# Windowed attention on TensorE in smaller tiles: scores in eight tiles over two banks, values in four

## The chip, the cores and the metric

One Trainium2 chip, eight cores. Each core runs the same program on its own sequence of 512 tokens; nothing is exchanged. The time is the device time of the slowest core in microseconds. TensorE, VectorE, ScalarE and GpSimd compute, SyncE (SP) issues the DMA transfers.

## What is computed

For each of 8 sequences (512 tokens, 128 features) two branches are multiplied. One is a chunked attention (8 heads of 16, chunks of 12 tokens, relative positions); its work is spread thinly through the other. The other is six layers of a windowed attention and a feed-forward part. Of that layer this case touches the middle:

```python
qkv = x @ Wqkv                      # 16 heads of 64
q = l2norm(q) * qs; k = l2norm(k) * ksc
q, k = rotary(q), rotary(k)
# windows of 32 tokens; each looks at itself and the window before (64 keys)
sim = einsum('bhwie,bhwje->bhwij', bq, bk2) * 8
sim = where(mask, -inf, sim)        # mask: (i < j) | (i > j + 32) | no key
attn = softmax(sim)
out = einsum('bhwij,bhwje->bhwie', attn, bv2)
x = x + ffn(layernorm(out @ Wo))    # with the residual of attention too
```

The result is out = hidden + chunked(hidden) * silu(layers(hidden)) in outline, in f32.

## The kernel before

The work of a layer is cut into units: a block of 128 tokens (4 per layer, `tb`) and a half of the heads (8 heads, `hf`), 48 units in six layers. Unit `u` enters in slot `u`, and each slot does one step of several units: the projections of unit `slot`, the turning (transposing) of normalised queries and keys of unit `slot - 1`, the scores of `slot - 2`, the turning of the softmax weights and the values of `slot - 3`. `attention_out` copies the finished heads of `slot - 4`. The output projection, the centring, the variance and the feed-forward part of a block come in the odd or the even slots only (`OUT_SLOT`, `NORM_SLOT`, `DOWN_SLOT`). The order on each engine is written out by hand, in `tensor`, `scalar`, `vector`, `gpsimd` and `sync`, with semaphores between them. On TensorE an even slot runs: query projection, variance, key and value projection, score mask, scores, turned weights, feed-forward, turned queries, turned keys, values. An odd slot runs: query and key projection, score mask, down projection, value projection, scores, turned weights, turned queries, output projection, a step of the chunked attention, values, centring, turned keys.

PSUM has eight banks; scores use bank `SC`, values bank `O`. TensorE first writes the mask into the scores' bank (L517, a bf16 matmul with the identity), then adds the scores (L327): per pair of heads and per window one matmul. The stationary operand is `qT`, 128 rows by 64 columns, in which the two heads of the pair lie apart with zeros between them, so that 32 queries of two heads give 64 columns; the moving operand is 64 keys. Two such matmuls stand side by side (`tile_position` (0, 0) and (0, 64)). An f32 matmul shows as two records in the profile. VectorE takes the maxima (L1080) and subtracts them (L1089), ScalarE takes the exponentials (L753), VectorE sums and inverts, GpSimd scales (L1335), TensorE turns the weights (L314). ScalarE copies the lower half of the partitions into `pt` (`weights_copied`, L703), VectorE the upper half (`weights_copied_on_vector`, L1071). Values (L341) are again matmuls of 128 rows (two windows of 64 keys one above the other, zeros in `pt` for the wrong one), 64 columns of `vnat` or of `vsh`, which holds the values moved by 32 tokens and is filled by DMA. ScalarE copies the heads to `oT` (L692); the output projection is L598.

The queries are put apart by two copies on ScalarE (`turned_queries`, L771). In odd slots ScalarE copies the turned queries of the unit before first (L771), then the turned keys (L780), the inverse norms, the squares of the keys (L843), and then the heads (L692); in even slots the heads come first. In even slots there are two loads of the function table (L878, L886), around the gates' gelu (L720), and then the exponentials (L753). The chunked attention has its own tiles of 64 rows by 32 columns (`bias_step`, L362; `chunk_scores`, L374) and of 64 columns (`chunk_values`, L385, two side by side). Its heads are gathered by VectorE (L1228) at the end of six of the slots.

Of the kernel before, what the change touches and what calls it, by code (L numbers as in the profile page):

```python
# [17 lines left out]
P = 128  # L18
# [79 lines left out]
def masks():  # L98

    p = np.arange(P)  # L100
    i, second = p % WIN, p // (2 * WIN)
# [4 lines left out]
    m[second == 0, 0, 0, 0:WIN] = NEG  # L106
    return m.reshape(P, 2, P)
# [56 lines left out]
def local_semaphores(sem):  # L164
# [5 lines left out]
             "lower_weights_copied upper_weights_copied heads_ready heads_copied stream_zero stream_lower "  # L170
# [11 lines left out]
def program(nc, t, sb, ps, cs, ts, out):  # L182
# [3 lines left out]
    maskb, identb, eps = sb("maskb", [P, 2, S], BF16), sb("identb", [P, P], BF16), sb("eps", [P, 1])  # L186
# [13 lines left out]
    vnat, vsh = sb("vnat", [P, 2, INNER]), sb("vsh", [P, 3, INNER])  # L200
    sq, prod, qs = sb("sq", [P, 2, S]), sb("rprod", [P, 2, 2, S]), sb("qs", [P, 2, 2, S])
    ssq, gs, rr = sb("ssq", [P, 16]), sb("gs", [P, 16]), sb("rr", [P, 16])

    qT = sb("qT", [P, 2, 4, 4, 2, WIN])
# [4 lines left out]
    pt = sb("pt", [P, 4, 2, 2, 2, WIN])  # L209
# [4 lines left out]
    sg, gated = sb("sg", [P, 2, P]), sb("gated", [P, 2, P])  # L214
# [6 lines left out]
    sT = sb("sT", [P, BT])  # L221
    stat, mv = sb("stat", [P, TB, 6]), sb("mv", [P, TB, 2])
# [36 lines left out]
    def shifts(n):  # L259

        return 16 * sum(1 + (unit(u)[1] < TB - 1) for u in range(n))
# [16 lines left out]
    def heads_apart(u, e):  # L278
        return qT[e * DH:(e + 1) * DH, u % 2].rearrange("p a w e i -> p (a w) e i")[:, :, e]

# [15 lines left out]

    def keys_apart(a):
        return pt[a * DH:(a + 1) * DH].rearrange("p g w e a i -> p (g w e) a i")[:, :, a]

    def tensor(pe):  # L300
# [16 lines left out]
        def scores(u):  # L317
# [284 lines left out]
        def window_values(slot):  # L602
            u = slot
            if has(u - 3):
                pe.wait_ge(ts["lower_weights_copied"], u - 3 + 1)
                pe.wait_ge(ts["upper_weights_copied"], u - 3 + 1)
# [3 lines left out]
                if u == 3:  # L610
                    pe.wait_ge(cs["keys_copied"], 1)
# [873 lines left out]
```

## Time and profile before

| | |
|---|---|
| time, median of 3 | 466.4 us (465.77 to 466.81) |
| time of the profiled execution | 463.92 us |
| its span, slowest core | 462.1 us (the eight: 458.1 to 462.1) |
| TensorE matmul / weight load busy | 432.3 us (94%) / 363.8 us (79%) |
| VectorE busy | 415.0 us (90%) |
| ScalarE busy | 392.2 us (85%) |
| GpSimd busy | 330.0 us (71%) |
| granted TensorE clock of the cores | 0.986 to 0.994 |
| DMA | 31.73 MB |

A record's duration on TensorE is a modelled one, and records overlap; the distance from the start of one block of records to the start of the next is what it takes. Times in rows are microseconds from the start of the span; L is the line of the kernel.

### The profile page before, as it was taken

Reading aid. Unit: us, or ns where it says so; the run is one execution under the profiler, and the core shown is the slowest. Engines: PE = TensorE matmul, PEld = TensorE weight load, DVE = VectorE, ACT = ScalarE, POOL = GpSimd, SP = SyncE. Lnnn points to the kernel's source line nnn. Section 1 sums busy time; section 2 is a strip of 40 time slices with the busy share of each in tenths; the row PEclk is TensorE's granted clock in tenths of the full one; section 3 lists DMA queues with packets and bytes.
Section 4 is the critical chain, followed back from the end, with each engine's and each line's share of the span. In section 5 each row is a group of like instructions: output and inputs, shape, how many; then the busy total and the mean of one; then the engine's idle time right before and its main releaser. Section 6 shows DMA issues by size and latency. Waiting matters only on the chain.

```text
span 462.1 us, 15177 instructions; the slowest of 8 cores (458.1 to 462.1 us)
## 1 busy us (share of the span) xinstructions
PE 432.3 (94%) x5826; PEld 363.8 (79%) x5826; DVE 415.0 (90%) x744; ACT 392.2 (85%) x834; POOL 330.0 (71%) x312
## 2 busy tenths in 40 slices
PE   2787999999999999999999999899999999999984
PEld 1466788888888888888888888788888878888873
DVE  4877999999999998999999999999999999999873
ACT  3468899889999989988988998879989978888864
POOL 4866988858877956977876888768788867467210
PEclk9998999999999999999999999999999999999997
DMA  6862100512120512220322120231311001310000
GB/s 164 264 200 77 42 24 20 162 48 70 56 60 21 160 49 69 56 58 18 113 96 70 56 58 19 62 126 40 107 43 34 26 25 30 117 44 22 17 7 18
DMA packets 15295, 31.73 MB, mean 69 GB/s; under 512 B 2220, under 2 KB 6264, under 8 KB 14584
## 3 DMA queue, kind: packets, MB, share of 16 engines
q1 hardware_dynamic: 15224, 30.76, 22.4%
q8 instruction: 48, 0.79, 0.7%
q14 instruction: 23, 0.19, 0.1%
HBM read 18.39 MB, written 0.56 MB: 41 GB/s over the span
## 4 chain that ended last, share of the span: by engine, by line
PE 56%; ACT 19%; DVE 15%; issue 7%; DMA 2%; SPq 0%; ACTq 0%; DVEq 0%
PE ps L314 9%; PE ps L327 7%; PE ps L341 6%; PE ps L302 6%; PE ps L598 6%; PE ps L304 5%; PE ps L303 5%; PE ps L351 4%; ACT qT L771 3%; DVE rprod L1165 3%; DVE ssq L1108 2%; PE ps L497 2%; ACT L878 2%; ACT sq L843 2%; ACT kT L780 2%
## 5 line engine op out<-in xcount | busy, mean ns | idle before, releaser
L1165 DVE TENSOR_TENSOR rprod<-ps,tab 128x1024 f32<-128x1024 f32 x96 | 117.0, 1220 | 11.9 <-PE ps L304 7.9
L1299 POOL TENSOR_TENSOR qs<-rprod 128x512 f32<-128x512 f32 x96 | 122.4, 1290 | 0.1
L1335 POOL TENSOR_TENSOR pr<-pr,rinv 128x512 f32<-128x512 f32 x48 | 50.1, 1043 | 99.8 <-DVE rinv L1103 99.8
L1315 POOL TENSOR_TENSOR qs<-qs,rr 128x512 f32<-128x512 f32 x96 | 98.1, 1043 | 5.5 <-ACT rr L761 5.0
L302 PE MATMUL ps<-wh,xl 128*128 128x512 f32 x144 | 66.8, 464 | 8.1 <-DVE cob L1228 3.6
L327 PEld LDWEIGHTS ps<-kT,qT 128*64 128x64 f32 x1536 | 49.5, 139 | 17.7 <-issue 14.2
L327 PE MATMUL ps<-kT,qT 128*64 128x64 f32 x1536 | 56.1, 227 | 3.5 <-ACT kT L780 3.4
L314 PE MATMUL ps<-con,qs 128*128 128x128 f32 x384 | 58.6, 276 | 0.4 <-DVE pt L1071 0.4
L1108 DVE TENSOR_REDUCE ssq<-sq 128x16 f32<-128x1024 f32 x48 | 58.3, 1214 | 0.7
L304 PE MATMUL ps<-wh,xh 128*128 128x512 f32 x144 | 58.2, 404 | 0.0
L303 PE MATMUL ps<-wl,xh 128*128 128x512 f32 x144 | 58.0, 403 | 0.0
L771 ACT COPY qT<-ps 64x512 f32<-64x512 f32 x96 | 55.5, 578 | 0.6
L341 PE MATMUL ps<-pt,vsh 128*64 128x64 f32 x768 | 49.8, 228 | 1.0 <-issue 0.9
L341 PE MATMUL ps<-pt,vnat 128*64 128x64 f32 x768 | 47.6, 222 | 0.0
L314 PEld LDWEIGHTS ps<-con,qs 128*128 128x128 f32 x384 | 45.3, 143 | 2.5 <-issue 0.7
L598 PE MATMUL ps<-oT,wo 128*128 128x128 f32 x384 | 47.0, 276 | 0.3 <-ACT oT L692 0.2
L341 PEld LDWEIGHTS ps<-pt,vsh 128*64 128x64 f32 x768 | 39.3, 137 | 9.3 <-issue 6.9
L598 PEld LDWEIGHTS ps<-oT,wo 128*128 128x128 f32 x384 | 44.8, 192 | 0.6 <-ACT oT L692 0.6
L351 PE MATMUL ps<-fn,w 128*128 128x128 f32 (+1 forms) x288 | 40.9, 281 | 1.6 <-DVE fn L1038 1.6
L302 PEld LDWEIGHTS ps<-wh,xl 128*128 128x128 f32 x144 | 27.8, 193 | 16.2 <-issue 8.4
L341 PEld LDWEIGHTS ps<-pt,vnat 128*64 128x64 f32 x768 | 39.4, 138 | 0.0
L703 ACT COPY pt<-ps 64x512 f32<-64x512 f32 x48 | 27.8, 580 | 12.3 <-PE ps L314 12.1
(134 smaller groups left out, 965.4 us busy)
## 6 DMA issues: line engine op xcount, KB each, us to landing
vsh<-vnat SPq DMA_DIRECT2D x48, 192.0 KB, 2.4
raw<-in_Wqkv SPq DMA_DIRECT2D x5, 1536.0 KB, 9.4
wo<-in_Wo SPq DMA_DIRECT2D x6, 512.0 KB, 3.6
vsh<-vnat SPq DMA_DIRECT2D x36, 64.0 KB, 2.2
w<-in_W SPq DMA_DIRECT2D x6, 341.0 KB, 3.3
raw<-in_Wqkv SPq DMA_DIRECT2D x6, 256.0 KB, 7.6
w<-in_W SPq DMA_DIRECT2D x6, 192.0 KB, 2.6
rot<-in_rotary SPq DMA_DIRECT2D x1, 704.0 KB, 8.6
```

Source lines behind the costliest of these rows:

```text
L302: nc.tensor.matmul(dst, al, bh, start=True, stop=False)
L303: nc.tensor.matmul(dst, ah, bl, start=False, stop=False)
L304: return nc.tensor.matmul(dst, ah, bh, start=False, stop=True)
L314: last = nc.tensor.transpose(ps[:, dst, m * P:(m + 1) * P], src[:, m * P:(m + 1) * P], ident)
L327: last = nc.tensor.matmul(ps[strip:strip + DH, SC, col:col + DH], qT[:, u % 2, hp, w], kT[:, hf, hp, tb * P + w * WIN:tb * P + w * WIN + D ...
L341: last = nc.tensor.matmul(ps[e * DH:(e + 1) * DH, O, hp * P:(hp + 1) * P] .rearrange("p (a w i) -> p a w i", a=2, w=2)[:, :, wlo, :], v[:, ...
L598: last = nc.tensor.matmul(ps[:, ff_bank(first), 0:P], wo[:, p, :], oT[:, p, :], start=(p == 0), stop=(p == HP - 1))
L771: last = nc.scalar.copy(heads_apart(u, e), ps[e * DH:(e + 1) * DH, T1, :] .rearrange("p (g i) -> p g i", i=WIN))
L1108: nc.vector.tensor_reduce(ssq[:], sq[:].rearrange("p a (h d) -> p (a h) d", d=DH), AX_X, ALU.add).then_inc(ts["squares_summed"], 1)
L1165: return nc.vector.tensor_tensor(prod[:, :, j, :].rearrange("p c (h d) -> p c h d", d=DH), ps[:, bank, :].rearrange("p (h d) -> p h d", d= ...
L1299: nc.gpsimd.tensor_tensor(qs[:, u % 2, j].rearrange("p (h s d) -> p h s d", s=2, d=HALF), prod[:, 0, j].rearrange("p (h s d) -> p h s d", ...
L1315: nc.gpsimd.tensor_tensor(q3, q3, rr[:, 8 * j:8 * j + 8].unsqueeze(2).broadcast_to([P, 8, DH]), ALU.mult).then_inc(ts["normed"], 1)
```

## The change

Scores: each matmul is one head and one window. The stationary operand is 64 rows (one head of the pair `e`) by 32 columns (the queries of one window), so eight tiles fill the array: row half `e`, column strip `w`. Row half `e` writes bank `SC + e`, so the scores take the first 256 columns of both banks, and their partitions are the tokens in order. The queries need not be put apart any more: one copy instead of two. The mask is written into both banks, by two matmuls of 256 columns. Values: each matmul is one head and one window, 64 rows (the 64 keys) by 64 columns, with 32 moving columns, in four tiles; row half `x` writes bank `SC + x`. A head's keys can lie in the other row half than its values, so four or five further DMA copies per unit swap row halves of the values (`vnx`, `vsx`). The turned weights are copied once, by ScalarE; VectorE's copy goes. The order changes in three places: the score mask waits for the copied heads of the unit before (`heads_copied`), values wait for `maxima_subtracted` of the unit whose scores are in the banks, and in odd slots `attention_out` stands ahead of `turned_keys`. `chunk_keys` moves from slot 2 to slot 1. Some memsets get smaller.

```diff
@@ scores
             for hp in range(4):
+                col = (2 * (hp % 2) + hp // 2) * DH
                 for w in range(4):
-                    strip = w % 2 * DH
-                    col = (hp * 2 + w // 2) * DH
-                    last = nc.tensor.matmul(
-                        ps[strip:strip + DH, SC, col:col + DH], qT[:, u % 2, hp, w],
-                        kT[:, hf, hp, tb * P + w * WIN:tb * P + w * WIN + DH],
-                        start=False, stop=True, skip_group_check=True, tile_position=(0, strip))
+                    for e in range(2):
+                        rows, strip = e * DH, w * WIN
+                        last = nc.tensor.matmul(
+                            ps[strip:strip + WIN, SC + e, col:col + DH],
+                            qT[rows:rows + DH, u % 2, hp, strip:strip + WIN],
+                            kT[rows:rows + DH, hf, hp, tb * P + strip:tb * P + strip + DH],
+                            start=False, stop=True, skip_group_check=True, tile_position=(rows, strip))
@@ values
-            for hp in range(4):
-                for wlo in range(2):
-                    for e in range(2):
-                        v = vnat[:, b % 2] if wlo else vsh[:, b % 3]
-                        h = hf * 8 + hp * 2 + e
-                        last = nc.tensor.matmul(
-                            ps[e * DH:(e + 1) * DH, O, hp * P:(hp + 1) * P]
-                            .rearrange("p (a w i) -> p a w i", a=2, w=2)[:, :, wlo, :],
-                            v[:, h * DH:(h + 1) * DH], pt[:, hp, wlo, e],
-                            start=True, stop=True, skip_group_check=True, tile_position=(0, e * DH))
+            for m in range(2):
+                for w in range(4):
+                    for x in range(2):
+                        for e in range(2):
+                            rows, own = x * DH, w // 2 == x
+                            if own:
+                                v, c = (vnat[:, b % 2] if w % 2 else vsh[:, b % 3]), hf * S + x * 2 * P
+                            else:
+                                v, c = (vnx[:, b % 2] if w % 2 else vsx[:, b % 3]), hf * 2 * P
+                            c += (2 * m + e) * DH
+                            col = m * P + w * WIN
+                            last = nc.tensor.matmul(
+                                ps[e * DH:(e + 1) * DH, SC + x, col:col + WIN],
+                                v[rows:rows + DH, c:c + DH], pt[rows:rows + DH, e, m, w * WIN:(w + 1) * WIN],
+                                start=True, stop=True, skip_group_check=True, tile_position=(rows, e * DH))
@@ score_masks
                 after(pe, "maxima_subtracted", u - 2)
+                after(pe, "heads_copied", u - 3)
@@
-                nc.tensor.matmul(ps[:, SC, :], identb[:], maskb[:, int(tb > 0), :], start=True, stop=False,
-                                 skip_group_check=True)
+                for bank in (SC, O):
+                    nc.tensor.matmul(ps[:, bank, 0:2 * P], identb[:], maskb[:, int(tb > 0), :], start=True,
+                                     stop=False, skip_group_check=True)
@@ window_values
                 after(pe, "heads_copied", u - 3)
+                after(pe, "maxima_subtracted", min(u - 2 + 1, NU))
@@ weights_copied
-            nc.scalar.copy(keys_apart(0), ps[0:DH, T0, :].rearrange("p (g i) -> p g i", i=WIN)).then_inc(
-                ts["lower_weights_copied"], 1)
+            nc.scalar.copy(pt[:].rearrange("p e m n -> p (e m n)"), ps[:, T0, :]).then_inc(
+                ts["turned_weights_copied"], 1)
@@ turned_queries
-            for e in range(2):
-                last = nc.scalar.copy(heads_apart(u, e), ps[e * DH:(e + 1) * DH, T1, :]
-                                      .rearrange("p (g i) -> p g i", i=WIN))
-            last.then_inc(ts["turned_queries_copied"], 1)
+            nc.scalar.copy(qT[:, u % 2].rearrange("p a n -> p (a n)"), ps[:, T1, :]).then_inc(
+                ts["turned_queries_copied"], 1)
@@ scalar, odd slots
                 turned_queries(act, u - 2)
+                attention_out(act, u)
             turned_keys(act, u - 2)
@@
-            if slot % 2 == 1:
-                attention_out(act, u)
@@ vector
             maxima(dve, u)
-            weights_copied_on_vector(dve, u)
             differences(dve, u)
@@ sync
+                lower, upper = slice(hf * S, hf * S + 2 * P), slice(hf * S + 2 * P, hf * S + S)
+                x = slice(hf * 2 * P, hf * 2 * P + 2 * P)
+                sp.dma_start(vnx[0:DH, b % 2, x], vnat[DH:P, b % 2, lower]).then_inc(ts["values_shifted"], 16)
+                sp.dma_start(vnx[DH:P, b % 2, x], vnat[0:DH, b % 2, upper]).then_inc(ts["values_shifted"], 16)
+                sp.dma_start(vsx[0:DH, b % 3, x], vnat[WIN:P - WIN, b % 2, lower]).then_inc(ts["values_shifted"], 16)
+                sp.dma_start(vsx[P - WIN:P, b % 3, x], vnat[0:WIN, b % 2, upper]).then_inc(ts["values_shifted"], 16)
+                if tb < TB - 1:
+                    sp.dma_start(vsx[DH:P - WIN, (b + 1) % 3, x], vnat[P - WIN:P, b % 2, upper]).then_inc(
                         ts["values_shifted"], 16)
```

## Rows read from the trace of the kernel before

**Rows 1.** Busy time of each engine in two stretches; columns as in the first line.
```profile
core 0: us, PE busy (x) PEld busy (x) DVE busy (x) ACT busy (x) POOL busy (x), PEclk, DMA share, GB/s
60.00:150.00 90.00, 90.00 (x1378) 75.68 (x1376) 83.58 (x152) 80.99 (x177) 70.36 (x66) 1.00 0.20 58
300.00:428.00 128.00, 126.77 (x1724) 108.70 (x1724) 122.04 (x216) 113.76 (x241) 94.11 (x87) 1.00 0.19 58
```

**Rows 2.** Timeline of TensorE over two slots: start, duration, line, records.
```profile
325.55 0.38 PE L448 MATMUL ps<-fq,con 128*128 128x128 f32 x2
...
327.49 1.15 PE L327 MATMUL ps<-kT,qT 128*64 128x64 f32 x32
328.57 0.66 PE L314 MATMUL ps<-con,pr 128*128 128x128 f32 x4
...
331.36 0.34 PE L341 MATMUL ps<-pt,vsh 128*64 128x64 f32 x4
...
332.44 0.50 PE L302 MATMUL ps<-wh,xl 128*128 128x512 f32 x1
...
333.94 0.39 PE L517 MATMUL ps<-maskb,identb 128*128 128x512 bf16 x1
...
339.50 0.80 PE L374 MATMUL ps<-q,kc 64*32 64x48 f32 x64
340.24 0.34 PE L341 MATMUL ps<-pt,vsh 128*64 128x64 f32 x4
...
343.04 0.39 PE L448 MATMUL ps<-fq,con 128*128 128x128 f32 x2
```

**Rows 3.** Timeline of TensorE around two other blocks of small tiles.
```profile
56.59 0.54 PE L362 MATMUL ps<-q,relp 64*32 64x48 f32 x32
57.06 0.34 PE L341 MATMUL ps<-pt,vsh 128*64 128x64 f32 x4
...
197.62 0.95 PE L385 MATMUL ps<-probs,vs 24*64 24x48 f32 x32
198.50 0.34 PE L341 MATMUL ps<-pt,vsh 128*64 128x64 f32 x4
```

**Rows 4.** Groups by line on VectorE: busy us, mean ns, idle before.
```profile
L1071 DVE COPY pt<-ps 64x512 f32<-64x512 f32 x48 | 33.3, 695 | 3.2 <-PE ps L314 1.8
L1089 DVE TENSOR_TENSOR pr<-ps,mx 128x512 f32<-128x512 f32 x48 | 33.2, 691 | 1.4
...
L1215 DVE TENSOR_TENSOR probs<-ps,bias 128x384 f32<-128x384 f32 x3 | 1.7, 558 | 0.1
```

**Rows 5.** Timeline of ScalarE from the even to the odd slot.
```profile
325.97 0.37 ACT L745 ACTIVATE fr<-ps,eps 128x128 f32<-128x128 f32 x1
...
332.21 0.63 ACT L753 ACTIVATE pr<-pr 128x512 f32<-128x512 f32 x1
332.75 1.16 ACT L771 COPY qT<-ps 64x512 f32<-64x512 f32 x2
...
335.26 0.58 ACT L692 COPY oT<-ps 128x512 f32<-128x512 f32 x1
```

**Rows 6.** Timeline at the start of slot 19.
```profile
173.92 0.62 ACT L753 ACTIVATE pr<-pr 128x512 f32<-128x512 f32 x1
...
174.81 0.39 PE L517 MATMUL ps<-maskb,identb 128*128 128x512 bf16 x1
```

**Rows 7.** Waits from 26 to 62 us: us in total, times, longest.
```profile
PE ps L327 <- ACT kT L780: 3.4, 2, 3.1
```

**Rows 8.** Waits of TensorE from 100 to 400 us.
```profile
PE ps L302 <- DVE cob L1228: 3.6, 6, 1.5
```

**Rows 9.** Timeline near the end.
```profile
435.79 0.39 PE L517 MATMUL ps<-maskb,identb 128*128 128x512 bf16 x1 [0.22 <-DVE pr L1089]
...
437.56 0.57 ACT L692 COPY oT<-ps 128x512 f32<-128x512 f32 x1
...
438.18 2.05 PE L598 MATMUL ps<-oT,wo 128*128 128x128 f32 x16
```

**Rows 10.** Issue of one transfer on the SP queue, and its landing (KB, us).
```profile
305.36 0.51 SPq L1425 DMA_DIRECT2D vsh<-vnat  x1
...
vsh<-vnat SPq DMA_DIRECT2D x48, 192.0 KB, 2.4
```

More of the change, by code:

```diff
@@ L100, in masks @@
     p = np.arange(P)
-    i, second = p % WIN, p // (2 * WIN)
+    i, first = p % WIN, p < WIN
     j = np.arange(2 * WIN)
@@ L105, in masks @@
     m = np.tile(m, (1, 2, 2, 1)).astype(np.float32)
-    m[second == 0, 0, 0, 0:WIN] = NEG
+    m[first, 0, :, 0:WIN] = NEG
     return m.reshape(P, 2, P)
@@ L200, in program @@
     vnat, vsh = sb("vnat", [P, 2, INNER]), sb("vsh", [P, 3, INNER])
+    vnx, vsx = sb("vnx", [P, 2, S]), sb("vsx", [P, 3, S])
     sq, prod, qs = sb("sq", [P, 2, S]), sb("rprod", [P, 2, 2, S]), sb("qs", [P, 2, 2, S])
     ssq, gs, rr = sb("ssq", [P, 16]), sb("gs", [P, 16]), sb("rr", [P, 16])
-    qT = sb("qT", [P, 2, 4, 4, 2, WIN])
+    qT = sb("qT", [P, 2, 4, P])
     kT = sb("kT", [P, 2, 4, WIN + S])
@@ L207, in program @@
     pr = sb("pr", [P, 2, S])
-    pt = sb("pt", [P, 4, 2, 2, 2, WIN])
+    pt = sb("pt", [P, 2, 2, P])
     oT = sb("oT", [P, HP, P])
@@ L221, in program @@
     sT = sb("sT", [P, BT])
+    zeros = sT[:, 0:D]
     stat, mv = sb("stat", [P, TB, 6]), sb("mv", [P, TB, 2])
@@ L259, in shifts, with scores_read @@
     def shifts(n):
-        return 16 * sum(1 + (unit(u)[1] < TB - 1) for u in range(n))
+        return 16 * sum(5 + 2 * (unit(u)[1] < TB - 1) for u in range(n))
+    def scores_read():
+        return ps[:, SC:O + 1, 0:2 * P].rearrange("p b (g n) -> p b g n", n=DH)
     def after(eng, name, count):
@@ L617, in turn_keys @@
                 pe.wait_ge(ts["normed"], 2 * (u - 1) + 2)
-                after(pe, "lower_weights_copied", u - 3 + 1)
-                after(pe, "upper_weights_copied", u - 3 + 1)
+                after(pe, "turned_weights_copied", u - 3 + 1)
                 turn(T0, qs[:, (u - 1) % 2, 1]).then_inc(ts["keys_turned"], 1)
@@ L691, in attention_out @@
             after(act, "attention_projected", b)
-            nc.scalar.copy(oT[:, hf * 4:hf * 4 + 4, :].rearrange("p a n -> p (a n)"),
-                           ps[:, O, :]).then_inc(ts["heads_copied"], 1)
+            nc.scalar.copy(oT[:, hf * 4:hf * 4 + 4, :].rearrange("p (x m) n -> p x (m n)", x=2),
+                           ps[:, SC:O + 1, 0:2 * P]).then_inc(ts["heads_copied"], 1)
     def weights_copied(act, u):
@@ L895, in scalar @@
                     nc.scalar.copy(vtok.rearrange("p t d -> p (t d)"), ps[:, SC, :]).then_inc(cs["values_copied"], 1)
+                    chunk_keys(act)
                 biases_copied(act, slot)
@@ L1062, in gated_up @@
             last.then_inc(ts["hidden_ready"], 1)
-    def weights_copied_on_vector(dve, u):
-        if has(u - 3):
-            dve.wait_ge(ts["weights_turned"], u - 3 + 1)
-            after(dve, "heads_ready", u - 3)
-            if u == 3:
-                dve.wait_ge(ts["zeros_set"], 4)
-                dve.wait_ge(cs["zeros_stored"], 16 * 2)
-            nc.vector.tensor_copy(keys_apart(1),
-                                  ps[DH:, T0, :].rearrange("p (g i) -> p g i", i=WIN)).then_inc(
-                                      ts["upper_weights_copied"], 1)
     def maxima(dve, u):
-        s3 = ps[:, SC, :].rearrange("p (g n) -> p g n", n=DH)
         if has(u - 2):
             dve.wait_ge(ts["scores_ready"], u - 2 + 1)
-            nc.vector.tensor_reduce(mx[:], s3, AX_X, ALU.max).then_inc(ts["maxima_ready"], 1)
+            nc.vector.tensor_reduce(mx[:].rearrange("p (b g) -> p b g", b=2), scores_read(), AX_X, ALU.max).then_inc(ts["maxima_ready"], 1)
     def differences(dve, u):
-        s3 = ps[:, SC, :].rearrange("p (g n) -> p g n", n=DH)
-        p3 = pr[:, u % 2].rearrange("p (g n) -> p g n", n=DH)
+        p4 = pr[:, u % 2].rearrange("p (b g n) -> p b g n", b=2, n=DH)
+        m3 = mx[:].rearrange("p (b g) -> p b g", b=2)
         if has(u - 2):
@@ L1282, in gpsimd @@
         nc.gpsimd.memset(kT[:, :, :, 0:WIN], 0.0).then_inc(ts["zeros_set"], 1)
-        nc.gpsimd.memset(vsh[:, 0, :], 0.0).then_inc(ts["zeros_set"], 1)
-        nc.gpsimd.memset(qT[:], 0.0).then_inc(ts["zeros_set"], 1)
-        nc.gpsimd.memset(pt[:], 0.0).then_inc(ts["zeros_set"], 1)
+        nc.gpsimd.memset(vsh[0:WIN, 0, :], 0.0).then_inc(ts["zeros_set"], 1)
+        nc.gpsimd.memset(vsx[:, 0, :], 0.0).then_inc(ts["zeros_set"], 1)
+        nc.gpsimd.memset(zeros, 0.0).then_inc(ts["zeros_set"], 1)
         def first_weights_left(part):
@@ L1421, in sync @@
                 if u == 0:
-                    sp.wait_ge(ts["zeros_set"], 2)
+                    sp.wait_ge(ts["zeros_set"], 3)
                 else:
```

35 lines of the change are left out of this document (10 added, 25 removed).

## The prediction

> **What bounds the kernel now.** I read the busy shares by stretch first. TensorE is busy for all 90.00 us of 60 to 150 us and for 126.77 of 128 us of 300 to 428 us; VectorE stands at 122.04 and ScalarE at 113.76 of the same 128 us [rows 1]. So TensorE sets the pace, but the two others follow within 5 to 13 us: any time given to TensorE lasts only until one of them is late. Since a busy TensorE is not one at its peak, the timeline tells more: the start of one block of instructions to the start of the next is its real price. Two slots (one block of 128 tokens, two groups of eight heads) go from the variance matmul at 325.55 us to that at 343.04 us. I cut them in two: the **even part**, from the variance matmul of the even slot (L448, 325.55) to the score mask of the odd slot (L517, 333.94), 8.39 us; the **odd part**, from there to the next variance matmul (343.04), 9.10 us [rows 2]. Slots 7 to 47 hold 21 such pairs. In both parts TensorE's blocks follow each other without a gap, so a cheaper block is worth its whole difference, if nothing else is late.
>
> **Scores and values on TensorE.** Scores now: 32 records, 327.49 to 328.57, 1.08 us. Values now: 32 records, 331.36 to 332.44, 1.08 us [rows 2]. Two matmuls stand side by side in either. After the change each has 64 records: scores in eight tiles of 64 rows by 32 columns with 64 moving columns, values in four tiles of 64 by 64 with 32 moving columns. What does a record cost there? The chunked attention runs already in eight 64 by 32 tiles: 64 records of 48 columns in 0.74 us (339.50 to 340.24) [rows 2], 32 records in 0.47 us (56.59 to 57.06) [rows 3]. The difference is 0.27 us for 32 records, 8.4 ns each, and a fixed 0.20 us for entering and leaving. *Scores*: if the 8.4 ns are the rate at which instructions go out, 0.20 + 64 x 0.0084 = 0.74 us; if they grow with the columns (64 for 48), 11.2 ns and 0.92 us. Between them I take 0.83: 0.25 us less per slot. *Values*: no row shows four tiles. Lower bound: columns halve, the rate of issue stays, 0.74 us. Upper bound: in the nearest 64-column-wide tiles, two side by side, 32 records took 0.88 us (197.62 to 198.50) [rows 3], that is 21 ns each after the fixed 0.20; if four tiles ran no better than those two, 0.20 + 64 x 0.021 = 1.54 us. The row in small tiles of half height is nearer, since the row halves are what is new: I take 0.82, 0.26 us less. Together 0.51 us less per slot. The two masks of 256 columns instead of one of 512 move the same columns; I price them at nothing extra, as they share one load pattern (a tenth of a us at worst, in the odd part only).
>
> The same rows meet a rule that speaks against the change. In tiles, 64 records left in 0.74 us, 11.6 ns from one to the next [rows 2]. The Trainium skill ("TensorEngine Tiling (Array Packing)", Instruction Overhead) puts some 60 cycles of overhead on each matmul and warns against taking the tiling out of a dimension that is already small, which is what values do (64 columns to 32). By it 64 records are 1.6 us at 2.4 GHz, not 0.74 to 0.92; this trace's eight-tile rows do not agree, its two-tile row (21 ns) nearly does.
>
> **VectorE and ScalarE.** VectorE loses the copy of the upper weights, 695 ns in each slot, which stands between maxima and differences [rows 4]. Its reads across two banks keep their length: an add over two banks took 558 ns for 384 columns, in line with 691 ns for 512 from one (estimate: 133 ns more for 128 columns) [rows 4]. ScalarE's two query copies (1.16 us) become one; a copy of 128 partitions by 512 took 0.58 us, like one of 64 [rows 5], so 0.58 us less, and its copy of the weights, now 128 partitions, costs the same. Both were hidden behind TensorE, so directly nothing, but VectorE gets 0.7 us per slot against TensorE's 0.51 and stays off the path.
>
> **The new wait.** Values now also write the scores' bank and scores the values' bank. So the score mask must wait until ScalarE has copied the heads of the slot before, and values until VectorE has subtracted the maxima. The second is harmless: VectorE finishes earlier by the copy it lost. In even slots the first is harmless too, since the heads are copied first in the slot. In odd slots it is not. ScalarE runs without a pause from 325.97 (L745, started by the variance matmul) through two table loads to the exponentials, which end at 332.84 [rows 5]. Behind them now come one query copy (0.59) and the heads (0.59): ready at 334.08 with 0.06 for handing over (estimate). The mask stood at 333.94 [rows 2, 5]. The even part is therefore ScalarE's, 0.14 us longer than before, however fast TensorE gets; the 0.51 us of that part are lost in the wait. Queued behind the mask on TensorE are the down projection, value projection and scores. In slots 19, 29 and 39 ScalarE has also done the chunked tanh and exponential: exponentials end at 174.54, the mask stood at 174.81 [rows 6], so 174.54 + 1.24 - 174.81 = 0.97 us. Sum: 18 x 0.14 + 3 x 0.97 = 5.4 us. The turned keys, copied behind the heads, come at the same time as before (0.58 saved, 0.58 put ahead).
>
> **Start, chunk slots, end.** At the start scores wait 3.4 us for ScalarE in two slots [rows 7]; a query copy less in each gives 0.5, 1.0 us in all. Six slots end with TensorE waiting for VectorE's chunk heads, 3.6 us [rows 8]; there VectorE's 0.7 counts, 0.2 more than TensorE's 0.51: 1.2 us. At the end the last score mask (435.79) must now wait for the heads copied at 437.56 + 0.57 = 438.13; today the output projection starts right then (438.18); after the change mask, scores and down projection (0.32 + 0.83 + 0.67) stand between [rows 9]: 1.8 us more.
>
> **Transfers.** The SP queue issues up to seven copies per slot instead of two, up to 256 KB more, in 1 KB rows. An issue takes 0.51 us and lands in 2.4 us [rows 10]: the last is there some 6 us after the values are copied, and they are read three slots (25 us) later. DMA is 19 to 20% busy [rows 1]. Hidden; without that cover values would wait some 6 us a slot (7 x 0.51 + 2.4). The smaller memsets lie ahead of a DMA that GpSimd awaits: nothing.
>
> **Sum.** Odd parts 21 x 0.51 = 10.7 less; even parts 5.4 more; chunk slots 1.2 less; start 1.0 less; end 1.8 more: 5.7 us less. The profiled execution took 463.92 us, so 458.2; its time lies 2.5 below the median of 466.4, to which the same difference gives **460.7 us**.
>
> **Rivals.**
> *Weights of the row halves aren't hidden (slower).* In eight tiles a tile got a record each 8 x 8.4 = 67 ns, although 48 columns cost 2 x 21 = 42 ns a tile in the two-tile row [rows 2, 3]. If the missing 25 ns are a load that stands open, it is a matter of tiles, and four tiles take 67 / 4 = 17 ns a record: values 1.28 us, 0.20 more than now. Then 0.05 is left of 0.51, and the sum is -1.0 + 5.4 - 1.2 - 1.0 + 1.8, 4 us more: 470.4. It decides from the point where the saving of a slot falls under 0.24 us (5.0 / 21), values above 1.09 us. Against it: two tiles hide a load of 64 columns. Chance 0.14.
> The Trainium skill ("TensorE: Matmul & The Clock Gate", LDWEIGHTS (loading the stationary operand)) gives a load its columns divided by 1.2 in ns, 53 for 64 columns; two loads and four tiles would be 26.7 ns a matmul, so values 1.05 us and the whole near 465.5. The two-tile row, a 64-column load per tile each 42 ns, is below that figure.
> *Row halves take turns (slower).* Scores then have four tiles, 0.93 + 0.20 = 1.13 us, values 1.08 (half the columns, twice the records). Nothing gained, 5.0 + 1.0 more: 472.4. Against it: at 48 columns four tiles can't reach 8.4 ns when two take 21 (that would be 10.5). Chance 0.09.
> *A floor per record (slower).* Values cost 1.54 us, 0.46 more, scores save 0.25: 0.21 more in either part, 42 x 0.21 = 8.8, with the long waits (3 x 0.76), start -1.0 and end +2.2: 12 more, 479. The Trainium skill's overhead rule, cited above, is this case. Chance 0.08.
> *The heads wait costs nothing*, because ScalarE finds its pause elsewhere: 42 x 0.51 less, -20.8 in sum: 445.6. Against it: ScalarE's chain has no idle entry. Chance 0.07.
> *The copies on the queue or another wait come late:* around 472, chance 0.10.
>
> **How the numbers follow.** The forecast has 0.52 and, with a saving of 0.3 to 0.7 us a slot, a range of its own of 457 to 465. The 8 in 10 range leaves out the free heads wait and the floor: 456.5 to 476. A change within 0.2% (0.9 us) is about what this kernel's timing can't tell from none. Of the forecast's 0.52 the smallest savings, 0.03, end within it; of the four slower rivals' 0.41, 0.04 (a load half hidden, say). Faster 0.49 + 0.07 = 0.56; same 0.07; slower 0.37.
>
> **What would show it.** The timeline after: scores block 0.74 to 0.92 us and values block 0.74 to 0.9 to the next start; in odd slots a TensorE wait of 0.5 to 0.7 us at the mask for ScalarE's oT copy, none in even slots; ScalarE unbroken from the variance to that copy; in slots 19, 29, 39 about 1.5 us; VectorE without L1071 and below 120 us per 128; no wait of values for transfers. Wrong it would be if the values block is above 1.1 us, or if odd parts shrink by less than 0.4 us.

## The result, and the profile after

| | before | after |
|---|---|---|
| time, median | 466.1 us (464.76 to 466.81, 4 runs) | 470.9 us (470.66 to 481.13, 4 runs) |
| ratio, 95% interval | | 1.010, 1.0075 to 1.0124 |
| profiled execution | 463.92 us | 470.66 us |
| TensorE matmul records | 5826 | 8946 |
| TensorE / VectorE / ScalarE busy | 432.3 / 415.0 / 392.2 us | 424.5 / 402.1 / 364.3 us |

The kernel became about 1% slower (the 481.13 is a disturbed run and is in no ratio). The forecast was 460.7 us and faster: the sign was wrong, and the time lies inside the range of 456.5 to 476. Every engine has less to do, and yet the slowest core takes longer.

The first view is the span and granted clock of each core. Before, the eight spans lay between 458.1 and 462.1 us.

```profile
core 0: 468.4 us, clock 0.972
core 1: 460.6 us, clock 0.982
core 2: 466.9 us, clock 0.983
core 3: 461.0 us, clock 0.985
core 4: 462.5 us, clock 0.994
core 5: 468.9 us, clock 0.983
core 6: 462.6 us, clock 0.990
core 7: 465.6 us, clock 0.979
```

The cores now differ by 8 us, on the same program with the same sizes of data. Something strikes them unequally, and the metric takes the slowest. The busy times of the two stretches, columns as in [rows 1]:

```profile
60.00:150.00 90.00, 87.81 (x2056) 72.99 (x2058) 81.08 (x144) 75.72 (x168) 70.78 (x66) 1.00 0.34 93
300.00:428.00 128.00, 124.50 (x2667) 105.17 (x2649) 118.84 (x203) 107.82 (x232) 94.70 (x88) 1.00 0.33 92
```

TensorE, which had been busy for 90.00 and 126.77 us of these [rows 1], is idle for 2 to 4 us in either. VectorE and ScalarE have room, as expected. The timeline of TensorE on core 5 over the two slots that answer to [rows 2]:

```profile
329.28 0.25 PE L350 MATMUL ps<-pt,vsh 64*64 64x32 f32 x2
...
330.34 0.49 PE L634 MATMUL ps<-X,con 128*128 128x128 f32 x2
...
331.81 0.39 PE L456 MATMUL ps<-fq,con 128*128 128x128 f32 x2
...
333.42 0.39 PE L528 MATMUL ps<-maskb,identb 128*128 128x256 bf16 x2
333.75 0.86 PE L329 MATMUL ps<-kT,qT 64*32 64x64 f32 x64
334.54 0.66 PE L315 MATMUL ps<-con,pr 128*128 128x128 f32 x4
...
340.21 0.38 PE L528 MATMUL ps<-maskb,identb 128*128 128x256 bf16 x2 [0.17 <-ACT oT L700]
...
349.06 0.38 PE L456 MATMUL ps<-fq,con 128*128 128x128 f32 x2
```

Scores take 0.79 us to the next start (333.75 to 334.54; before 1.08), values 1.06 (329.28 to 330.34; before 1.08) [rows 2]. The even part is 8.40 us (331.81 to 340.21; before 8.39), the odd part 8.85 (to 349.06; before 9.10). So an undisturbed pair of slots saves 0.24 us. ScalarE from the even to the odd slot, on the same core, answers to [rows 5]:

```profile
338.48 0.63 ACT L758 ACTIVATE pr<-pr 128x512 f32<-128x512 f32 x1
339.01 0.57 ACT L773 COPY qT<-ps 128x512 f32<-128x512 f32 x1
339.48 0.59 ACT L700 COPY oT<-ps 128x512 f32<-128x512 f32 x1
```

The heads end at 340.07 and the mask starts at 340.21. ScalarE sets this slot's mask, as forecast. And the waits of TensorE on core 5 from 100 to 400 us, as in [rows 8] (total, times, longest):

```profile
PE ps L315 <- issue: 4.0, 1, 4.0
PE ps L528 <- ACT oT L700: 3.8, 8, 1.0
PE ps L303 <- DVE cob L1215: 3.6, 5, 1.5
PE ps L609 <- issue: 1.0, 1, 1.0
PE ps L350 <- issue: 0.5, 1, 0.5
```

The first line was not among the steps of the prediction: one idle stretch of 4.0 us that no semaphore explains. The timeline shows it between the first and second of four transposes with one source and one destination:

```profile
231.54 0.86 PE L329 MATMUL ps<-kT,qT 64*32 64x64 f32 x64
232.33 0.33 PE L315 MATMUL ps<-con,pr 128*128 128x128 f32 x1
236.63 0.90 PE L315 MATMUL ps<-con,pr 128*128 128x128 f32 x3 [3.97 <-issue]
```

Nothing can be awaited there: the group's waits stand ahead of its first matmul. The DMA view of 222 to 237 us says what else was going on (queue: packets, MB, share of 16 engines; issues: KB each, us to landing):

```profile
q8 instruction: 2, 0.03, 0.9%
issues: line engine op xcount, KB each, median us to landing
raw<-in_Wqkv SPq DMA_DIRECT2D x1, 1536.0 KB, 11.2
```

The next layer's projection weights, 1.5 MB in one transfer issued at 225.82, were landing. In these 15 us two packets came on the queue that brings instructions. By the trace's DMA records they start at 222.0 and 233.9, 11.9 us apart, where the median in this kernel is 5.7; the stop ends 2.7 us after the second starts. That queue over the whole span, first before and then after the change:

```profile
q8 instruction: 48, 0.79, 0.7%
q8 instruction: 72, 1.18, 1.0%
```

With weight loads TensorE has 11652 records before and 17892 after, so the queue's bytes come to 66 to 68 a record in either (estimate): these are TensorE's instructions. And the busy times by 4 us, columns as in [rows 1]:

```profile
228.00:232.00 4.00, 3.86 (x71) 2.80 (x67) 3.92 (x7) 3.71 (x10) 3.06 (x4) 1.00 0.76 209
232.00:236.00 4.00, 0.65 (x33) 0.37 (x27) 3.48 (x4) 0.12 (x1) 3.37 (x3) 0.84 0.96 291
236.00:240.00 4.00, 3.37 (x16) 3.38 (x17) 0.00 (x0) 1.56 (x3) 0.00 (x0) 0.50 0.17 44
240.00:244.00 4.00, 4.00 (x82) 3.73 (x82) 2.14 (x5) 1.61 (x4) 0.00 (x0) 0.80 0.42 109
```

While TensorE stands, DMA is 96% busy. After it, the granted clock is 0.50, that is 1.2 GHz in place of 2.4, so the stop costs more than its 4 us: core 5 is 5.5 us behind the quickest core in that slot (26).

Two measures follow from this. **Stops**: idle time of TensorE put down to issue from 60 to 440 us, summed over a core's waits. **Slot distances**: score mask to score mask, the smallest over the cores for each slot; their sum is what the kernel would take between first and last mask if no core were struck, save where all are. (Cores 2 and 4 of the kernel before lack records of masks and are left out there.) The sum goes from 404.1 to 400.8 us; what core 5 takes beyond these smallest distances is 14.0 us, and the cores of before had 0.5 to 3.6 (core 0, the slowest: 3.0). The whole is then: 462.1 - 3.3 + (14.0 - 3.0) + 0.3 (first mask later) - 1.2 (end after the last mask) = 468.9 us, core 5's span.

### The profile page after: what moved, and what is told of

Its sections match the earlier page's. It is cut to its first block, busy times and chain, and to the rows that moved or that the text cites. A ratio compares the mean times of both kernels' runs of the same rounds, so it can differ in the third digit from the quotient of the medians.

```text
span 468.9 us, 21545 instructions; the slowest of 8 cores (460.6 to 468.9 us)
## 1 busy us (share of the span) xinstructions
PE 424.5 (91%) x8946; PEld 353.1 (75%) x8946; DVE 402.1 (86%) x696; ACT 364.3 (78%) x786; POOL 327.5 (70%) x312
## 4 chain that ended last, share of the span: by engine, by line
PE 52%; ACT 22%; DVE 15%; issue 8%; DMA 2%; SPq 0%; POOL 0%; ACTq 0%; DVEq 0%
PE ps L315 8%; PE ps L609 7%; PE ps L350 6%; PE ps L303 5%; PE ps L305 4%; PE ps L304 4%; PE ps L329 4%; ACT L886 4%; ACT L878 4%; PE ps L505 3%; DVE rprod L1153 3%; ACT gx L725 2%; ACT sq L845 2%; DVE ssq L1096 2%; PE ps L359 2%
## 5 line engine op out<-in xcount | busy, mean ns | idle before, releaser
L350 PE MATMUL ps<-pt,vsh 64*64 64x32 f32 x768 | 49.7, 223 | 1.4 <-DVE pr L1077 1.4
L609 PE MATMUL ps<-oT,wo 128*128 128x128 f32 x384 | 48.8, 281 | 1.5 <-issue 1.0
L350 PE MATMUL ps<-pt,vsx 64*64 64x32 f32 x768 | 48.7, 223 | 0.5 <-issue 0.5
L350 PE MATMUL ps<-pt,vnat 64*64 64x32 f32 x768 | 48.8, 221 | 0.2 <-issue 0.2
L609 PEld LDWEIGHTS ps<-oT,wo 128*128 128x128 f32 x384 | 46.5, 198 | 1.8 <-issue 1.2
L329 PEld LDWEIGHTS ps<-kT,qT 64*32 64x32 f32 x3072 | 33.6, 105 | 18.6 <-issue 15.6
L350 PE MATMUL ps<-pt,vnx 64*64 64x32 f32 x768 | 47.4, 221 | 0.0
L350 PEld LDWEIGHTS ps<-pt,vsh 64*64 64x64 f32 x768 | 38.9, 136 | 9.8 <-issue 7.1
L329 PE MATMUL ps<-kT,qT 64*32 64x64 f32 x3072 | 41.7, 224 | 4.7 <-ACT kT L781 2.6
L708 ACT COPY pt<-ps 128x512 f32<-128x512 f32 x48 | 28.2, 586 | 21.0 <-PE ps L315 20.8
```

Of the source, the lines that this page charges most:

```text
L329: last = nc.tensor.matmul(ps[strip:strip + WIN, SC + e, col:col + DH], qT[rows:rows + DH, u % 2, hp, strip:strip + WIN], kT[rows:rows + DH ...
L350: last = nc.tensor.matmul(ps[e * DH:(e + 1) * DH, SC + x, col:col + WIN], v[rows:rows + DH, c:c + DH], pt[rows:rows + DH, e, m, w * WIN:(w ...
L609: last = nc.tensor.matmul(ps[:, ff_bank(first), 0:P], wo[:, p, :], oT[:, p, :], start=(p == 0), stop=(p == HP - 1))
```

## Experiments

Stops in us per core, 0 to 7, from one profile of each kernel. Records missing from a trace can pass for a stop (e9 and e10 show 2.9 on the same cores 0 and 6 and 0.0 on the others), so small values on one core mean little. The last column is the ratio to the kernel before, with its interval. e7 and e8, each run once, stand with their question below.

| kernel | stops | mean | time us | ratio |
|---|---|---|---|---|
| before | 0.5 0.0 3.4 0.0 4.0 0.4 0.4 1.0 | 1.2 | 466.1 | |
| after | 7.9 2.8 8.1 4.3 5.9 7.6 6.1 5.9 | 6.1 | 470.9 | 1.010 (1.0075 to 1.0124) |
| e1 after, no swap copies | 2.7 5.0 2.7 6.0 2.7 5.6 6.2 3.1 | 4.3 | 470.4 | 1.011 (1.005 to 1.017) |
| e2 before, with the copies | 0.2 1.1 4.7 0.0 4.4 0.4 0.0 0.8 | 1.5 | 466.1 | 1.000 (0.997 to 1.003) |
| e3 after, load in six | 0.6 0.4 0.0 0.4 0.0 2.3 0.0 0.0 | 0.5 | 462.9 | 0.995 (0.991 to 0.998) |
| e4 after, heads first | 5.5 5.8 8.9 4.9 4.1 6.3 5.7 6.2 | 5.9 | 467.0 | 1.005 (1.001 to 1.009) |
| e5 e3 and e4 | 1.1 0.0 2.0 0.7 0.2 0.0 1.4 0.0 | 0.7 | **458.0** | 0.984 (0.979 to 0.988) |
| e6 before, load in six | 3.6 0.4 0.4 0.4 0.0 0.0 3.4 0.0 | 1.0 | 465.7 | 0.999 (0.996 to 1.003) |
| e9 before, records doubled | 2.9 0.0 0.0 0.0 0.0 0.0 2.9 0.0 | 0.7 | 543.3 | 1.168 (1.153 to 1.184) |
| e10 e9, load in six | 2.9 0.0 0.0 0.0 0.0 0.0 2.9 0.0 | 0.7 | 542.6 | 1.167 (1.151 to 1.182) |
| e11 before, four tiles | 5.8 0.9 3.7 1.1 2.4 1.6 4.5 2.6 | 2.8 | 466.9 | 1.002 (1.000 to 1.005) |
| e12 e11, load in six | 3.4 0.0 0.2 0.4 0.4 0.4 4.1 0.2 | 1.1 | 463.8 | 0.995 (0.991 to 0.998) |

Counting only stops of more than 0.8 us leaves the missing records out. The eight cores together then have 0 such stops before the change and 22 after it (44 us), 16 in e1, 3 in e2, 2 in e3, 22 in e4, 2 in e5, 5 in e11, and none in e6, e9, e10 and e12.

**Are the swap copies the cause?** e1 takes the copies out of the changed kernel; e2 puts them into the kernel before.

```diff
-                sp.dma_start(vnx[0:DH, b % 2, x], vnat[DH:P, b % 2, lower]).then_inc(...)
-                ...                                  (all vnx and vsx copies)
-                v, c = (vnx[:, b % 2] if w % 2 else vsx[:, b % 3]), hf * 2 * P
+                v, c = (vnat[:, b % 2] if w % 2 else vsh[:, b % 3]), hf * S + x * 2 * P
```

> The changed kernel without its four or five row-swap copies per unit; the values matmuls of the other row half read vnat or vsh in place of vnx or vsx, so those heads' values are not the right ones. Instruction count, tiles, banks and waits stay. Theory A (TensorE stops when its next 16 KB of instructions arrive late, because they queue behind the weight load and the swap copies): stops in slots 10, 18, 26 and 34 shrink to under half of the changed kernel's 14 us on the slowest core, time 462 to 466 us. Theory B (the number of instructions alone does it, whatever the transfers): stops stay, 469 to 472 us. Theory C (the wait of the odd slot's mask for the heads is what costs): no change, 470 to 471 us.

> The kernel before with the same four or five further copies per unit, into buffers that nobody reads; values wait for them too. Old tiles, old instruction count. Theory A in the form that traffic alone suffices: 470 us or more, stops behind the weight loads. Theory B or A in the form that both are needed: 466 to 468 us.

e1 470.4 us, e2 466.1 us. Theory A's 462 to 466 us for e1 did not come: the copies' 12.2 MB are not, by themselves, what makes the kernel slower. But they seem to add to the stops. The four profiles with the copies and the changed kernel's instruction count (after, e4, e7, e8) have a mean of 5.7 to 6.7 us and 22 or 23 stops over 0.8 us; e1, the only one without, has 4.3 us and 16, and e2 has 3 where the kernel before has none. What that is worth in time is below what these runs can tell.

**Is it the 1.5 MB load?** e3 cuts it in six of 256 KB, one a slot, each waiting for the one before; ScalarE's rounding of a part waits for that part. e6 does the same to the kernel before.

```diff
-                    sp.dma_start(raw[:], t["Wqkv"][l + 1]).then_inc(ts["projections_in"], 16)
+                    sp.wait_ge(ts["projections_in"], 16 * (6 * l + part))
+                    sp.dma_start(halves(raw, None, part), t["Wqkv"][l + 1, :, o:o + S]).then_inc(
+                        ts["projections_in"], 16)
```

> The changed kernel with the 1.5 MB load of the next layer's projections cut into six of 256 KB, one issued per slot in slots 0 to 5 of the layer, each waiting for the one before. Theory A: the 16 KB of instructions are no longer held up behind 1.5 MB; stops of the slowest core from 14 us to under 5, 461 to 465 us. Theory B or C: 470 to 471 us.

> The kernel before with its projections loaded in six transfers. If the load of 1.5 MB holds up instructions only at the changed kernel's doubled number, 465 to 466.5 us; if it costs the old kernel as well (stops of 3.0 to 3.6 us on its slowest cores), 463 to 464.5 us.

e3 462.9 us, 8 us below the changed kernel; e6 465.7, the same as before. So the stops take both, the load in one piece and the changed kernel. The waits of TensorE in e3 on its slowest core, 60 to 440 us:

```profile
PE ps L528 <- ACT oT L700: 6.5, 6, 2.0
PE ps L303 <- DVE cob L1215: 3.8, 6, 1.5
PE ps L304 <- issue: 1.2, 1, 1.2
PE ps L305 <- issue: 1.1, 1, 1.1
```

The 4.0 us stop is gone. With e3 the sum of the smallest slot distances is 398.6 us, 5.5 below the kernel before: this is what the change is worth to TensorE when instructions arrive in time. (In the changed kernel itself all eight cores stop in slots 10 and 26, so its smallest distances still hold 2 us of stops.)

**What does the heads wait cost?** e4 puts `attention_out` ahead of `turned_queries` in odd slots, e5 does that on top of e3.

```diff
-                turned_queries(act, u - 2)
                 attention_out(act, u)
+                turned_queries(act, u - 2)
```

> The changed kernel with the heads copied ahead of the turned queries in odd slots, 0.6 us earlier. Theory C: TensorE's wait at the odd mask (6.7 us over 12 in the profile) goes, 464 to 466 us. Theory A: only the undisturbed slots gain, up to 0.3 us in each of 21 odd ones, the stops stay: 466 to 470 us, and the longest chains still have stops behind the weight loads.

> The changed kernel with both edits: heads copied ahead of the turned queries in odd slots, and the next layer's projections loaded in six transfers of 256 KB. If the loss is the stops plus the odd slots' wait, the two gains add: undisturbed slots near 394 us in sum (400.8 in the changed kernel, 395.7 with heads first, 398.6 with six loads), stops under 6 us on the slowest core, time 457 to 460 us, faster than before by 1.3 to 2%. If they share one cause, 462 to 463 us, as with six loads alone.

In e4, even mask to odd mask is 6.46 us on core 1:

```profile
328.73 0.39 PE L456 MATMUL ps<-fq,con 128*128 128x128 f32 x2
330.35 0.39 PE L528 MATMUL ps<-maskb,identb 128*128 128x256 bf16 x2
336.81 0.39 PE L528 MATMUL ps<-maskb,identb 128*128 128x256 bf16 x2
```

In the changed kernel it is 6.79 (333.42 to 340.21), before 6.77. So the wait took back 0.33 us in each such slot, all that scores (0.29) and values (0.02) had gained. The smallest slot distances sum to 395.7 us, 5.1 below the changed kernel. Both together, e5, give 458.0 us, faster than both kernels. It still isn't at the sum of its slots: its cores span 446.0 to 456.2 us. The busy times on its slowest core around the end of slot 22, where TensorE awaits `X` from VectorE (0.6 us) and then the chunk heads (1.4 us):

```profile
188.00:192.00 4.00, 4.00 (x115) 3.79 (x93) 3.96 (x4) 2.95 (x7) 4.00 (x5) 1.00 0.51 167
192.00:196.00 4.00, 2.39 (x84) 1.89 (x76) 3.85 (x7) 2.31 (x5) 1.26 (x2) 0.83 0.39 101
196.00:200.00 4.00, 3.64 (x10) 3.00 (x11) 2.93 (x7) 1.39 (x5) 2.80 (x3) 0.50 0.17 53
200.00:204.00 4.00, 4.00 (x85) 2.98 (x84) 2.90 (x4) 3.73 (x7) 4.00 (x5) 0.82 0.23 65
```

TensorE is idle for 1.6 of 4 us and then runs at 0.50. Slots 22 and 32 cost this core 3.9 us each beyond the quickest core. That is the next thing to mend in e5; it was not tried.

**What sets the values block?** e7 moves 16 columns instead of 32, e8 loads 32 columns instead of 64. (Not in the cut below: the heads are copied with a scale of zero in both.)

```diff
# e7
-  ps[e * DH:(e + 1) * DH, SC + x, col:col + WIN], ..., pt[rows:rows + DH, e, m, w * WIN:(w + 1) * WIN],
+  ps[e * DH:(e + 1) * DH, SC + x, col:col + WIN // 2], ..., pt[rows:rows + DH, e, m, w * WIN:w * WIN + WIN // 2],
# e8
-  ps[e * DH:(e + 1) * DH, SC + x, col:col + WIN], v[rows:rows + DH, c:c + DH], ...
+  ps[e * DH:e * DH + WIN, SC + x, col:col + WIN], v[rows:rows + DH, c:c + WIN], ...
```

> The changed kernel with 16 moving columns in place of 32 in each matmul of values (half of the queries left out), and the heads copied with a scale of zero, so that attention's part is left out. If the 64 records of values (1.065 us a block) are bound by the stream of moving columns, the block falls to about 0.75 us; if by the weight loads of 64 columns, or by issue, it stays at 1.05 to 1.07 us.

> The changed kernel with 32 stationary columns in place of 64 in each matmul of values (half of each head's dimensions left out), and the heads copied with a scale of zero, so that attention's part is left out. If the block of values is bound by weight loads (54 ns a record in each of four tiles), it falls from 1.065 to 0.75 us; if by the stream or by a floor per record, it stays at 1.05 to 1.07 us.

TensorE's timeline, first e7, then e8:

```profile
333.72 0.23 PE L350 MATMUL ps<-pt,vsh 64*64 64x16 f32 x2
...
334.78 0.49 PE L634 MATMUL ps<-X,con 128*128 128x128 f32 x2
```

```profile
329.55 0.22 PE L350 MATMUL ps<-pt,vsh 64*32 64x32 f32 x2
...
330.24 0.49 PE L634 MATMUL ps<-X,con 128*128 128x128 f32 x2
```

Each was run once (475.9 and 471.5 us; only the block is read). Half the moving columns change nothing (1.06 us), half the stationary ones take a third off (0.69 us here, 0.72 in the median of the blocks). The weight load of 64 columns sets the block.

**Is the number of TensorE instructions the cause of the stops?** e9 splits each matmul of scores and of values in the kernel before by its moving columns; e10 adds the six loads.

```diff
-                    last = nc.tensor.matmul(ps[strip:strip + DH, SC, col:col + DH], qT[:, u % 2, hp, w], ...)
+                    for part in range(2):
+                        last = nc.tensor.matmul(ps[strip:strip + DH, SC, to:to + WIN], qT[:, u % 2, hp, w], ...)
                         ...                         (values alike, by `part` of `pt`)
```

> The kernel before with each matmul of scores and of values split in two by its moving columns (32 instead of 64), the stationary operand the same: the results are the same, and TensorE has as many instructions as the changed kernel, with none of its tiles in row halves, no shared banks and no new waits. Theory (TensorE's stops come from the number of its instructions, which are fetched while the 1.5 MB load of the next layer's projections is under way): the excess over the fastest core of each slot, 0.5 to 3.6 us in the kernel before, rises to 6 to 14 us on some cores, in slots 10, 18, 26 or 34, with a stop of some 2 to 4 us between two TensorE instructions that no semaphore parts. Rival (the stops belong to the row-half tiles or the two shared banks): the excess stays at 0.5 to 3.6 us and no slot shows a stop behind the load. Both: the two blocks grow, values to between 1.1 us (the moving columns set them) and 2.1 us (the loads do, 32 of 64 columns in each of two tiles), so the time is between 466 and 530 us.

> As the kernel before with split scores and values (e9), and the 1.5 MB load cut in six as in e3. Theory: the stops behind the load go; excess back to 0.5 to 4 us (8 at most, as in e3), and the time some 3 to 10 us below e9's. Rival: the same as e9 within 2 us.

No stop on any core beyond the 2.9 us of missing records, with nearly as many TensorE instructions as in the changed kernel: as stated, the theory fell. But the kernel takes 543 us, above the 530 expected at most, because both blocks came to the upper end, twice their length. TensorE in e9:

```profile
382.27 2.08 PE L329 MATMUL ps<-kT,qT 128*64 128x32 f32 x64 [0.16 <-issue]
384.27 0.66 PE L314 MATMUL ps<-con,pr 128*128 128x128 f32 x4
...
387.06 0.43 PE L344 MATMUL ps<-pt,vsh 128*64 128x32 f32 x8
...
389.07 0.50 PE L302 MATMUL ps<-wh,xl 128*128 128x512 f32 x1
```

Records of matmuls and weight loads go by at 33 per us over the span (8850 and 8898 in 541.7 us), against 38 in the changed kernel (2 x 8946 in 468.9) and 25 before. The theory was changed to one of the rate. e11 has the number of instructions of the changed kernel in blocks of the length of before: scores by head and window, 64 rows by 32 columns, in one bank; values with 32 of the 64 stationary columns each. e12 adds the six loads.

```diff
@@ scores
+                    for e in range(2):
+                        rows, own = e * DH, strip + e * WIN
+                        last = nc.tensor.matmul(
+                            ps[own:own + WIN, SC, col:col + DH], qT[rows:rows + DH, u % 2, hp, w, e],
+                            kT[rows:rows + DH, hf, hp, tb * P + w * WIN:tb * P + w * WIN + DH], ...)
@@ values
+                        for part in range(2):
+                            at = e * DH + part * WIN
+                            ... v[:, h * DH + part * WIN:h * DH + (part + 1) * WIN], pt[:, hp, wlo, e], ...
```

> The kernel before, with scores as one head and one window (64 rows by 32 columns, the four tiles of the row half's own strips, one bank as before, 64 moving columns) and values with 32 of the 64 stationary columns per matmul (128 rows by 32 columns, four strips side by side, 64 moving columns): the same results, 64 records a block in either, as many TensorE instructions as the changed kernel, but no shared banks, no new waits, no further copies and no rearranged partitions. e9 had that number in longer blocks (2.0 us) and no stops, so the number alone is not enough. Each tile takes a record of 64 moving columns as before, in four tiles instead of two, so I expect 0.8 to 1.1 us a block. Theory (TensorE stops when instructions go faster than they are fetched while the big load is under way): excess over the fastest core of a slot of 6 to 14 us on some cores, at slots 10, 18, 26 or 34, and the time 3 to 10 us above what the blocks give; 460 to 474 us. Rival (stops belong to something else in the changed kernel, its shared banks or its order): excess of 0.5 to 3.6 us as before, and the time as before or up to 10 us below it, as the blocks give.

> As e11, with the 1.5 MB load cut in six as in e3. Theory: the stops of e11 at slots 10, 18, 26 and 34 go and the time falls by 3 to 10 us against e11. Rival: the same as e11 within 2 us.

The blocks take 1.03 us each. e11's TensorE waits on core 2, 60 to 440 us:

```profile
PE ps L302 <- DVE cob L1232: 4.5, 6, 1.5
PE ps L314 <- issue: 2.4, 1, 2.4
PE ps L302 <- issue: 0.9, 1, 0.9
```

At 38 instructions per us the stops come back, in slots 10 and 18, behind the load, in a kernel with none of the changed kernel's banks, waits, copies or layout; with six loads core 2 has 0.2 us. In time, 466.9 against 463.8 us. Both parts of the changed theory hold in kind. In size they do not hold fully: e11 has 5 stops over 0.8 us and the changed kernel 22, at the same mean rate, and what e11's cores take beyond the smallest slot distances is 1.5 to 5.9 us where 6 to 14 were expected on some.

**Do the instruction packets come late?** The DMA records of the traces have each packet's start. In the changed kernel, over its eight cores, 21 of the 22 stops over 0.8 us end 2.2 to 2.8 us after a packet starts, the last one 3.5 us after. In 19 of the 22 that packet starts 8.3 to 12.3 us after the one before it, where the median is 5.7; the other three follow right behind such a late one. Of the 20 packets that start 9.7 us or more after the one before, 18 have a stop of 0.6 to 4.0 us behind them. In the kernel before, packets come late as well, up to 14.1 us apart, but there the median is 8.7, and no stop over 0.8 us follows. Cutting the load in six shortens the largest distance between packets on each core, from 9.8 to 12.3 us in the changed kernel to 8.1 to 9.6 in e3. So the stops are waits for instruction packets that the load delays, and the change made them show by using up a packet in two thirds of the time.

## Why the prediction was wrong

The steps against what was measured, by slots. The measured column is the difference of the smallest slot distances of e3 and the kernel before, which is the change without its stops. The stretch behind the last mask is added to it: the smallest over the cores is 24.5 us in e3 and 25.3 before.

| slots | predicted us | measured us |
|---|---|---|
| 3 to 6, start | -1.0 | -2.4 |
| odd 7 to 15 | 5 x 0.14 = +0.7 | -1.6 |
| odd 17 to 47 without the three | 13 x 0.14 = +1.8 | +0.1 |
| 19, 29, 39 | 3 x 0.97 = +2.9 | +2.5 |
| even 8 to 46 | 20 x -0.51 - 1.2 = -11.4 | -6.4 |
| 48, 49, end | -0.5 + 1.8 = +1.3 | +2.3 - 0.8 = +1.5 |
| sum | -5.7 | -6.3 |

- **The step that failed: "Transfers ... Hidden".** It looked at the time the copies need, and no wait for them shows. What wasn't priced is that TensorE's instructions arrive by the same DMA engines and can come late behind the 1.5 MB load. The page of the profile before shows their queue (48 packets, 72 after), and the number of records in the change was in the prediction's hands. Stops rose from a mean of 1.2 to 6.1 us a core, and the slowest core decides. e3 against the changed kernel gives their price in the metric: 8 us. Without it the kernel is at 462.9 us, 3 us faster than before, the way that was forecast if not by the 5.7. None of the rivals named this. "The copies on the queue or another wait come late" (around 472, 0.10) is nearest, but the wait is for no semaphore, and e1 keeps most of it without the copies. That "Weights of the row halves aren't hidden" gave 470.4 us, close to the measured 470.9, is chance: it wanted values at 1.28 us.
- **Values, 0.82 us: wrong, 1.06.** The rival's mechanism, weight loads that set the pace of four tiles, was right (e8), its price of 17 ns a record also nearly (1.06 / 64 = 16.6, fixed part included). The rival added 0.20 us on top and came to 1.28. The choice between two ends went to the eight-tile row "in small tiles of half height", but that row has loads of 32 columns. The width of the load mattered, not the rows: with 128 rows (e9) a tile takes 63 ns a record, with 64 rows 66 (1.06 x 4 / 64). The Trainium skill ("TensorE: Matmul & The Clock Gate", LDWEIGHTS (loading the stationary operand)) takes a load as its columns divided by 1.2 in ns, and the 1.05 us worked out from it ahead of the run agrees with the 1.06.
- **Scores, 0.83 us: right, 0.79.** 64 records of 64 columns in eight tiles take little more than the 48-column ones (0.74 [rows 2]). The overhead of some 60 cycles a matmul that the Trainium skill ("TensorEngine Tiling (Array Packing)", Instruction Overhead) states, taken for each record as in the prediction (1.6 us a block), is not borne out: 0.79 and 1.06 us, and in e8 0.69 us for 64 records of 32 columns by 32.
- **Slot saving 0.51 us: 0.31 at most.** Even slots 8 to 46 show it: 6.4 less instead of 11.4. The odd part shrinks by 0.25 us, under the 0.4 that the prediction named as a sign of being wrong. Put into its own sum, 0.31 gives 21 x 0.20 = 4.2 us more, 464.9: still faster, so this term alone did not turn the sign.
- **The heads wait: right in place and mechanism, 0.13 us too dear.** Even part 8.40 us in place of 8.53. ScalarE's successive copies start 0.47 us apart (339.01, 339.48) although each record lasts 0.57 to 0.59, and two of them were priced at their whole length. TensorE's wait at that mask is 0.17 us where 0.5 to 0.7 was named, as there was less saving to lose. In slots 19, 29 and 39 0.83 us came in place of 0.97. In slots 7 to 15 it doesn't bind: 7.40 to 7.09 us. With the loads in six, putting the heads first lowers the sum of the smallest slot distances by 6.3 us (398.6 in e3, 392.3 in e5): that is what the wait costs in all, as gains forgone.
- **Start: right in sign, short by half; end: 1.5 for 1.3, from other parts.** The last two masks each wait for the heads, not the last alone (1.43 and 1.20 us on core 1 of e3), and the stretch behind them gets 0.8 us shorter.
- **VectorE and ScalarE off the path:** right, 118.84 and 107.82 of 128 us.
- **A sum among the rivals:** the free heads wait comes by its own terms to 42 x 0.51 = 21.4 less and -0.4 for chunk slots, start and end, -21.8 and not -20.8. Nothing else hangs on it.

The undisturbed sum came out at -6.3 for -5.7 by luck, because the errors cancel: 5.0 us too much for the even slots, 5.8 too little for the start and the odd slots, 0.2 of cost too little for the end. Its nearness bears out none of its terms.

What stays open: why the changed kernel stops so much more than e11 at the same mean rate. The copies, which e11 lacks, are a part (22 stops over 0.8 us with them, 16 in e1), the rest is unexplained. The changed kernel's scores leave faster (64 records in 0.79 us, 1.03 in e11), which would fit a fetch that runs behind in bursts, but no run parts that from its banks or layout. Nor do the runs show by what the load holds the packets up.

## What to carry to other kernels

Count instructions as well as busy time: where a change raises an engine's number of them per us, look at idle time put down to issue and at what large transfer runs then, and cut that transfer into pieces, each waiting for the last. Price small tiles by the stationary columns per tile and the number of tiles side by side; where the load is narrow, by the moving columns too. Cost a chain on ScalarE by start-to-start distances. When cores that do the same work spread apart, compare slot by slot against the quickest core before explaining the mean.

## What the runs showed of the hardware

- A stop of TensorE of up to 4.0 us between two matmuls of one group, while DMA was 96% busy with a 1.5 MB load; gone with six loads of 256 KB.
- A record with 64 stationary columns takes a tile 63 to 68 ns whatever moves: two tiles, 64 records in 2.01 us with 32 moving columns (e9), 32 in 1.08 us with 64 (before); four tiles, 64 in 1.06 us with 32 or with 16. More tiles help, fewer moving columns don't. The two tiles of 24 rows and 48 moving columns in [rows 3] are a little quicker, 55 ns (0.88 us for 32).
- With 32 stationary columns the moving ones count: in four tiles, 64 records took 1.03 us with 64 moving columns (e11) and 0.69 us with 32 (e8).
- Instruction packets of 16 KB that a 1.5 MB load on the same DMA engines delays: up to 12.3 us apart in the changed kernel where 5.7 is the median, with a stop of TensorE that ends 2.2 to 2.8 us after the late packet starts (21 of 22; 3.5 in the last).
- The clock after idle time: in the changed kernel, behind the 4.0 us stop, 4 us at a granted 0.50 (1.2 GHz); in e5 on core 0, with TensorE idle for 1.6 of 4 us, 0.50 from 196 to 200 us. The kernel before had 1.00 on core 0 in the same microseconds.
